# Layer 3 of a four-layer kernel: the first product on dequantised input, the convolution's operand parts taken from PSUM

## What was changed

The scale of a token is now multiplied into the 8-bit input before the transposes, in fp32; the transposed input is split in a high and a low fp32r part, and the first product takes four passes (two parts, two halves of the features) with its weights in fp32r. The product that spread the scale, and the scaling after the first product, are gone. The high part of a chunk is copied from PSUM by ScalarE, and its low part is a subtraction on VectorE that reads PSUM; GpSimd has no part in it. Normalisation and gamma and beta are two fused operations per tile in place of three passes. The largest hidden value is taken in three pieces instead of two. The put-back is in two halves with `turn_largest` between them, and the order of the steps of every engine is new: the second product and `turn_input` stand before the last two convolutions. The buffer `raw` of layer 2 lies in `y_all`.

```diff
-                wq=[hold.sb(f"wq{i}", [P, KD * HID], BF16) for i in range(2)],
+                wq=[hold.sb(f"wq{i}", [P, KD * HID], (F32R, BF16)[i]) for i in range(2)],
...
-        raw = sb("raw", [P, KD * HID])
+        raw = y_all[:, 0:2, :, 2 * D:4 * D].rearrange("p j q n -> p (j q) n")
...
                 if at == 14:
                     settle()
-                    wst(nc.vector.tensor_scalar(raw[:], raw[:], ROUND, 1.0, ALU.subtract, ALU.min))
+                    wst(nc.vector.tensor_scalar(raw, raw, ROUND, 1.0, ALU.subtract, ALU.min))
                 if at == 15:
                     settle()
-                    wst(nc.vector.tensor_scalar(wq[i][:], raw[:], -1.0, None, ALU.max))
+                    wst(nc.vector.tensor_scalar(wq[i][:, :].rearrange("p (a n) -> p a n", a=2 * Q), raw, -1.0, None, ALU.max))
...
-            def lower_hidden(b, c):
-                pool.wait_ge(hc_hi, HC * b + c + 1)
-                nc.gpsimd.tensor_tensor(hc_part[:, 1, c % RING, :, :], hc[:, c % RING, :, :], hc_part[:, 0, c % RING, :, :].bitcast(F32),
-                                        ALU.subtract).then_inc(hc_lo, 1)
-
...
-                for c in range(6):
-                    if b is not None:
-                        lower_hidden(b, c)
-                    if o is not None and c >= 2:
-                        times_scale(o, c + 2)
+                ahead = f is not None and not is_last(f)
+                if ahead:
+                    lower_results(f + 1, 0)
+                    lower_results(f + 1, 1)
+                if o is not None:
+                    for c in range(HC // 2, HC):
+                        times_scale(o, c)
                 if f is not None:
                     pool.wait_ge(ve_ready, f + 1)
                     nc.gpsimd.tensor_tensor(small[:, 1, :], small[:, 0, :], neghalf[:], ALU.pow).then_inc(rs_ready, 1)
-                if b is not None:
-                    lower_hidden(b, 6)
-                if f is not None and not is_last(f):
-                    lower_results(f + 1, 0)
-                if b is not None:
-                    lower_hidden(b, 7)
-                if f is not None and not is_last(f):
-                    lower_results(f + 1, 1)
+                if ahead:
                     lower_results(f + 1, 2)
-                if f is not None:
-
-                    pool.wait_ge(dq_ready, f + 1)
-                    nc.gpsimd.tensor_tensor(diag[:], ident[:, :].unsqueeze(1).to_broadcast([P, TILES, P]),
-                                            small[:, 6, :].unsqueeze(2).to_broadcast([P, TILES, P]), ALU.mult).then_inc(diag_ready, 1)
-                if f is not None and not is_last(f):
                     lower_results(f + 1, 3)
 
...
-                act.wait_ge(hc_ready, HC * b + c + 1)
+                act.wait_ge(hc_done, HC * b + c + 1)
                 if c >= RING:
                     act.wait_ge(cv_done, HC * b + c - RING + 1)
-                nc.scalar.copy(hc_part[:, 0, c % RING, :, :], hc[:, c % RING, :, :]).then_inc(hc_hi, 1)
+                nc.scalar.copy(hc_part[:, 0, c % RING, :, 1:S + 1], bank[c % 2][:].rearrange("p (q n) -> p q n", q=Q)).then_inc(hc_hi, 1)
 
...
-                    upper_results(f + 1)
-                if b is not None:
                     gate(b, 5)
                     upper_hidden(b, 7)
+                if f is not None:
+                    for k in range(KD):
+                        act.wait_ge(xt_done, KD * f + k + 1)
+                        nc.scalar.copy(xh_part[:, 0, k, :], bank[6 + k][:]).then_inc(xhi_ready, 1)
                 if b is not None:
                     gate(b, 6)
                     gate(b, 7)
-                if f is not None:
-                    act.wait_ge(qt_done, f + 1)
-                    nc.scalar.copy(qt[:], bank[7][:].bitcast(BF16)).then_inc(qt_ready, 1)
-                    act.wait_ge(rb_done, f + 1)
-                    nc.scalar.copy(rb[:], bank[6][:]).then_inc(rb_ready, 1)
                 if o is not None:
 
                     for q in range(Q):
...
-            def scaled(b, c):
-
-                dve.wait_ge(hc_done, HC * b + c + 1)
-                if c >= RING:
-                    dve.wait_ge(cv_done, HC * b + c - RING + 1)
-                nc.vector.tensor_tensor(hc[:, c % RING, :, 1:S + 1], bank[c % 2][:].rearrange("p (q n) -> p q n", q=Q),
-                                        rb[:, :].rearrange("p (q n) -> p q n", q=Q), ALU.mult).then_inc(hc_ready, 1)
+            def lower_hidden(b, c):
+                dve.wait_ge(hc_hi, HC * b + c + 1)
+                nc.vector.tensor_tensor(hc_part[:, 1, c % RING, :, 1:S + 1], bank[c % 2][:].rearrange("p (q n) -> p q n", q=Q),
+                                        hc_part[:, 0, c % RING, :, 1:S + 1].bitcast(F32), ALU.subtract).then_inc(hc_lo, 1)
 
...
-            def normalize(f):
+            def center_and_scale(f):
+                dve.wait_ge(ln_in, 64 * f + 64)
+                for i in range(TILES):
+                    step(nc.vector.scalar_tensor_tensor(u[:, i, :], u[:, i, :], mv[:, i, 0:1], gamma[:, i // HT, :], ALU.subtract, ALU.mult))
+
+            def normalize_and_shift(f):
                 dve.wait_ge(rs_ready, f + 1)
+                settle(f)
                 for i in range(TILES):
-                    step(nc.vector.tensor_scalar(u[:, i, :], u[:, i, :], mv[:, i, 0:1], small[:, 1, i:i + 1], ALU.subtract, ALU.mult))
-
-            def scale_and_shift(f):
+                    step(nc.vector.scalar_tensor_tensor(u[:, i, :], u[:, i, :], small[:, 1, i:i + 1], beta[:, i // HT, :], ALU.mult, ALU.add))
+
+            def input_scale(f):
                 settle(f)
-                dve.wait_ge(ln_in, 64 * f + 64)
-                u4 = u[:, :, :].rearrange("p (q h) d -> p q h d", q=Q)
-                for i, (w, op) in enumerate(((gamma, ALU.mult), (beta, ALU.add))):
-                    nc.vector.tensor_tensor(u4, u4, w[:, :, :].unsqueeze(2).to_broadcast([P, Q, HT, D]), op).then_inc(gb_ready, 1)
-                    dve.wait_ge(gb_ready, 2 * f + i + 1)
-
-            def input_scale(f):
-                step(nc.vector.tensor_reduce(small[:, 2, :], u, AX_X, ALU.max, apply_absolute_value=True))
-                settle(f)
+                nc.vector.tensor_reduce(small[:, 2, :], u, AX_X, ALU.max, apply_absolute_value=True).then_inc(gb_ready, 1)
+                dve.wait_ge(gb_ready, f + 1)
                 step(nc.vector.tensor_scalar(small[:, 3, :], small[:, 2, :], 1e-5, None, ALU.max))
                 settle(f)
                 step(nc.vector.reciprocal(small[:, 4, :], small[:, 3, :]))
+                step(nc.vector.tensor_scalar(small[:, 6, :], small[:, 3, :], wstat[:, 0, 3:4], None, ALU.mult))
                 settle(f)
                 step(nc.vector.tensor_scalar(small[:, 5, :], small[:, 4, :], 127.0, None, ALU.mult))
-
-                nc.vector.tensor_scalar(small[:, 6, :], small[:, 3, :], wstat[:, 0, 3:4], None, ALU.mult).then_inc(dq_ready, 1)
                 settle(f)
 
             def eight_bit_input(f):
                 for i in range(TILES):
                     step(nc.vector.tensor_scalar(u[:, i, :], u[:, i, :], small[:, 5, i:i + 1], ROUND, ALU.mult, ALU.add))
-                assert m[0] == LN
                 settle(f)
-                nc.vector.tensor_scalar(all_of(qi), all_of(u), ROUND, None, ALU.subtract).then_inc(qi_ready, 1)
+                for i in range(TILES):
+                    nc.vector.tensor_scalar(u[:, i, :], u[:, i, :], ROUND, small[:, 6, i:i + 1], ALU.subtract, ALU.mult).then_inc(xq_ready, 1)
+                assert m[0] == LN, m[0]
+
+            def lower_input(f):
+                for k in range(KD):
+                    dve.wait_ge(xhi_ready, KD * f + k + 1)
+                    nc.vector.tensor_tensor(xh_part[:, 1, k, :], bank[6 + k][:], xh_part[:, 0, k, :].bitcast(F32), ALU.subtract).then_inc(xlo_ready, 1)
 
             HALF = HC // 2
-            SOON = 3
-
...
-            def largest(b, late):
-
-                chunks = slice(SOON, HC) if late else slice(0, SOON)
+            PARTS = (slice(0, 3), slice(3, 6), slice(6, HC))
+            JOINS = 4
+
+            def largest(b, part):
+                chunks = PARTS[part]
                 dve.wait_ge(s_ready, HC * b + chunks.stop)
-                nc.vector.tensor_reduce(all_of(tops[late]), s[:, chunks, :].rearrange("p c n -> p n c"), AX_X, ALU.max,
+                if part == 2:
+                    dve.wait_ge(th_ready, JOINS * b + 3)
+                nc.vector.tensor_reduce(all_of(tops[min(part, 1)]), s[:, chunks, :].rearrange("p c n -> p n c"), AX_X, ALU.max,
                                         apply_absolute_value=True).then_inc(th_ready, 1)
-                if late:
-                    dve.wait_ge(th_ready, 2 * b + 2)
-                    nc.vector.tensor_tensor(tops[0][:], tops[0][:], tops[1][:], ALU.max).then_inc(top_ready, 1)
+
+            def join(b, part):
+                dve.wait_ge(th_ready, JOINS * b + 2 * part)
```

(168 more changed lines are left out.)

38 lines of the change are left out of this document (12 added, 26 removed).

## What the kernel has to compute

```python
def _L3_cond_ref(hidden_states, language_ids, W1, b1, W2, b2, gamma, beta):
    h = jnp.einsum('bsh,bha->bsa', hidden_states, w1) + b1[language_ids][:, None, :]
    h = jax.nn.relu(h)
    adapted = jnp.einsum('bsa,bah->bsh', h, w2) + b2[language_ids][:, None, :]
    x = hidden_states + adapted
    mean = jnp.mean(x, axis=-1, keepdims=True)
    var = jnp.mean(jnp.square(x - mean), axis=-1, keepdims=True)
    normed = (x - mean) * jax.lax.rsqrt(var + LN_EPS)
    return normed * gamma[language_ids][:, None, :] + beta[language_ids][:, None, :]

def _L3_ffn_ref(x, w1, conv_w, conv_b, w2):
    def act_quant(x):                      # 8 bits, one scale per token
        scale = 127.0 / jnp.clip(jnp.max(jnp.abs(x), axis=-1, keepdims=True), 1e-05)
        return jnp.clip(jnp.round(x * scale), -128, 127) / scale
    def weight_quant(w):                   # -1, 0 or 1, one scale per matrix
        scale = 1.0 / jnp.clip(jnp.mean(jnp.abs(w)), 1e-05)
        return jnp.clip(jnp.round(w * scale), -1, 1) / scale
    def bit_linear(x, w):                  # act_quant(x) @ weight_quant(w).T
        ...
    h = bit_linear(x, w1)                  # 256 -> 1024
    h = depthwise_conv1d(h.transpose(0, 2, 1), conv_w, conv_b)   # 3 taps along the tokens
    h = h.transpose(0, 2, 1)
    h = jax.nn.silu(h)
    return bit_linear(h, w2)               # 1024 -> 256

x = x + _L3_ffn_ref(_L3_cond_ref(x, ...), ...)
```

## Baseline

| what | value |
|---|---|
| median of three runs | 1511.63 us (1505.23 to 1512.08) |
| span of the profiled execution | 1503.9 us |
| TensorE (PE) busy | 1230.2 us, 82% |
| VectorE (DVE) busy | 1074.8 us, 71% |
| ScalarE (ACT) busy | 590.0 us, 39% |
| GpSimd (POOL) busy | 481.6 us, 32% |

### Its profile

How to read it: one execution, slowest core, us unless ns; L and a number is a source line. 1 busy time by engine, 2 the same in 40 slices (tenths; PEclk the granted TensorE clock), 3 DMA queues, 4 the chain that set the end, 5 groups by cost and what they waited for, 6 DMA issues and landing times. The chain is left out here.

```text
span 1503.9 us, 19479 instructions
## 1 busy us (share of the span) xinstructions
PE 1230.2 (82%) x6058; PEld 921.9 (61%) x6058; DVE 1074.8 (71%) x1962; ACT 590.0 (39%) x1048; POOL 481.6 (32%) x386
## 2 busy tenths in 40 slices
PE   1889999999999998673698999998387777777864
PEld 1567676767676766451387888887265545555643
DVE  6777777777777773527768755554558899889885
ACT  2134343434343434333554555555142333233420
POOL 3130404040404030311431333330343454446442
PEclk9989999999999999795699999999698899999997
DMA  4323030303030211001202111100422210221000
GB/s 137 99 57 99 15 113 14 112 14 112 14 112 15 70 35 50 15 15 66 83 30 85 57 57 56 56 29 3 120 54 60 74 50 31 73 63 35 14 14 29
DMA packets 54823, 84.07 MB, mean 56 GB/s; under 512 B 13004, under 2 KB 45788, under 8 KB 50164
## 3 DMA queue, kind: packets, MB, share of 16 engines
q1 hardware_dynamic: 48224, 75.12, 16.2%
q10 hardware_dynamic: 6548, 8.30, 1.6%
HBM read 74.75 MB, written 8.65 MB: 55 GB/s over the span
## 5 line engine op out<-in xcount | busy, mean ns | idle before, releaser
L1929 PE MATMUL bank<-hc_part,taps 128*128 128x512 f32 x576 | 165.4, 433 | 37.2 <-ACT hc_part L1670 20.0
L1444 DVE TENSOR_TENSOR hid_lo<-hid,hid_hi 128x512 fp32r<-128x512 f32 x128 | 93.4, 734 | 97.0 <-ACT hid_hi L1346 96.8
L1929 PEld LDWEIGHTS bank<-hc_part,taps 128*128 128x128 f32 x576 | 111.4, 202 | 80.9 <-ACT hc_part L1670 24.7
L1620 POOL TENSOR_TENSOR hc_part<-hc,hc_part 128x516 fp32r<-128x516 f32 x64 | 92.2, 1446 | 187.8 <-ACT hc_part L1670 187.8
L1285 PE MATMUL bank<-w2hi,hid_hi 128*128 128x256 f32 x512 | 130.5, 287 | 4.4 <-ACT hid_hi L1346 4.4
L1345 ACT ACTIVATE hid<-bank 128x512 f32<-128x512 f32 x128 | 76.5, 597 | 137.0 <-PE bank L1268 137.0
L1285 PE MATMUL bank<-w2lo,hid_hi 128*128 128x256 f32 x512 | 129.0, 284 | 0.0
L745 PE MATMUL bank<-hg_part,wproj 128*128 128x512 f32 x384 | 116.0, 438 | 8.5 <-DVE hg_part L586 5.0
L378 POOL TENSOR_TENSOR xa_part<-y,xa_part 128x512 fp32r<-128x512 f32 x16 | 20.2, 1281 | 296.6 <-ACT xa_part L475 296.6
L413 ACT ACTIVATE hid<-bank 128x512 f32<-128x512 f32 x64 | 38.2, 596 | 195.2 <-PE bank L745 192.1
L1285 PEld LDWEIGHTS bank<-w2hi,hid_hi 128*128 128x128 f32 x512 | 98.2, 192 | 15.4 <-ACT hid_hi L1346 7.6
(11 more groups left out here) (259 smaller groups left out, 2822.4 us busy)
## 6 DMA issues: line engine op xcount, KB each, us to landing
w1raw<-in_L_ffn_w SPq DMA_DIRECT2D x8, 1024.0 KB, 5.5
w2raw<-in_L_ffn_w SPq DMA_DIRECT2D x8, 1024.0 KB, 4.8
w1e<-in_L_ffn_w SPq DMA_DIRECT2D x8, 1024.0 KB, 4.8
w2e<-in_L_ffn_w SPq DMA_DIRECT2D x8, 1024.0 KB, 4.8
places_b<-places SPq DMA_DIRECT2D x32, 256.0 KB, 4.7
xc<-in_xp SPq DMA_DIRECT2D x32, 129.0 KB, 2.2
xu<-in_xp SPq DMA_DIRECT2D x32, 128.0 KB, 2.2
xd<-in_xp SPq DMA_DIRECT2D x32, 128.0 KB, 2.3
```

The costliest lines, as they stand in the source:

```text
L1444: nc.vector.tensor_tensor(hid_lo[:, g % 2, :], hid[:, g % 2, :], hid_hi[:, g % 2, :].bitcast(F32), ALU.subtract).then_inc(lo_ready, 1)
L1620: nc.gpsimd.tensor_tensor(hc_part[:, 1, c % RING, :, :], hc[:, c % RING, :, :], hc_part[:, 0, c % RING, :, :].bitcast(F32), ALU.subtract). ...
L1929: return nc.tensor.matmul(out, lhsT, rhs, start=start, stop=stop)
```

## On the chip

The kernel now needs 3.9% less time.

The changed kernel takes 1451.14 us (median of four runs, 1450.44 to 1455.15), the kernel before, in four runs beside it, 1511.86 us (1505.23 to 1515.37): a ratio of 0.9613, 95% interval 0.9587 to 0.9639, 60.7 us less by the medians. The profiled execution spans 1449.0 us, the one before 1503.9 us; that is near the fastest run of the kernel before (1505.23 us), so the two profiles lie 54.9 us apart and not 60.7.

The account below looks back on a forecast made before the run. Rounds bound by VectorE before; after, VectorE and TensorE at 42 us each plus 3 to 4 us of waits give 45.8 us, 5.6 less. Six full rounds give 34 us, 36 in all: 1511.6 to 1476 us, range 1457 to 1500.

Parts of the forecast that it names:

- VectorE's work, 42 us a round: Layer 3, full round: VectorE's busy time was to fall from 46.2 us to about 42 us.
- The fused norm: VectorE, full round: norm passes of together 6.7 us become eight operations at 0.48 us, 3.8 us; 2.9 us gained.
- GpSimd's lighter list: GpSimd loses its low parts, 12 us a round, so VectorE's operations were to get shorter by some 3 us.
- TensorE's work, 42 us a round: Layer 3, full round: TensorE, busy 39.6 us, was to reach about 42 us with sixteen more products.
- Waits, 3 to 4 us a round on top of 42: Full round: waits of 3 to 4 us on two engines at 42 us, giving about 45.8 us.
- half of TensorE's waits in the convolution: TensorE waited 6.5 us a round in the convolution; about half of that was to go.
- the three-piece maximum: VectorE, full round: taking the maximum in three pieces was to gain perhaps 1 us.
- The rounds that are not full and the set-up, 2 us gained on balance: Short rounds and tail gain a few us; slower set-up and layer 2's laid-out weights take a few back.
- The rival of a slower kernel, bound by TensorE's four passes and a longer input chain: Both new loads uncovered on the round's critical chain: 1.5 us more in each of ten rounds, 1527 us; slower: chance 0.06.

## Looking back

### Why the prediction was wrong

The prediction named 1476 us with a range of 1457 to 1500, and the kernel took 1451.1 us: the way was right, the size too small. It rested on VectorE's work, TensorE's work and the waits in a full round, and on the rounds that are not full. It put a full round at 45.8 us; measured were 43.1, and 2.7 us in each of six full rounds are 16 of the 25 us that it missed.

- **VectorE's work, 42 us a round: right in the sum, by terms that cancelled.** Measured 41.95 us, from 46.18. The fused norm was to gain 2.9 us. It costs 5.4 us and not 3.8, as its first half runs beside GpSimd at 995 ns an operation; the price of 0.48 us came from an instruction with an operand in PSUM. With the norm put back to three passes VectorE was busy only 0.5 us more. The gain from GpSimd's lighter list was put at 3 us. With nothing changed in the kernel before but the subtractions that make the hidden chunks' low parts, moved from GpSimd to VectorE, 6.3 us came off VectorE's other instructions. In the change part of that is spent again: the 8-bit conversions went from 8.4 to 5.1 us, while the scaling of the hidden values (3.7 to 5.2 us) and the comparison of places (0.74 to 1.43 us each) now meet GpSimd's remaining work. That the sum came out is luck in part.
- **TensorE's work, 42 us a round: near.** Measured 40.4 us, of which the first product has 9.8 (thirty-three records), the estimate being 9.1.
- **Waits, 3 to 4 us a round on top of 42: this step failed.** VectorE waits 1.6 us in a round, where it waited 5.2. The prediction expected half of TensorE's waits in the convolution to stay, and took the three-piece maximum for a saving of 1 us of work. None of the convolution's waits stayed in the round read, and the three pieces save the 1 us and also keep 3.0 us of waiting out of the new order: with the maximum in two pieces VectorE idles 4.6 us, a full round takes 47.2 us and the kernel 1484.0 us.
- **The rounds that are not full and the set-up, 2 us gained on balance: somewhat too small.** Six full rounds at the 8.3 us by which one got shorter are 50 of the 54.9 us between the two profiles, which leaves about 5 us for the rest. The last 6 us or so of the miss are in the kernel before itself: its median in the comparison (1511.9 us) lies that much above the execution that was profiled.
- **The rival of a slower kernel, bound by TensorE's four passes and a longer input chain: did not occur.** With the second product and the turning of the input put back at the end of the round the kernel still took 1459.4 us, and with the two passes over the input's low part left out of the first product 1454.2 us.

The main cause of the measured outcome is that VectorE's list sets the pace of layer 3's rounds, before and after, and that the change shortens its work and its waits by about as much: 46.2 to 42.0 us busy and 5.2 to 1.6 us idle in one round. That its work sets the pace is shown by load: eight subtractions a round on GpSimd whose result nobody reads, 11.5 us in all, lengthened VectorE's same instructions by 7.8 us and the round by 7.7 us, and the kernel took 1509.9 us, all of the gain lost. This load stands at other places than the old low parts did, so it doesn't measure their share. For the waits: the maximum put back to two pieces, with 3.0 us of waiting and 1.0 us of work a round, loses 0.0209 of the time before (ratio 0.9822 against 0.9613), more than half of the gain. The fused norm and the place of the second product carry 0.0070 and 0.0045, and parts undone singly need not add up. Of the four waits that VectorE had before, 2.1 us for the first products, 0.8 us for the spread scale, 1.3 us for the transposed maximum and 0.5 us for GpSimd's power, two came back in part or whole when a step was undone: 1.6 us for the input, with the second product and the turning of the input put back at the end of the round, and 0.5 us for the power, with the norm in three passes. What removed the other two was not tried singly, nor was the split of the put-back.

VectorE is not the only limit. The changed kernel's rounds took 42.4 us at a granted clock of 1.00 and 43.6 us at 0.96, with VectorE busy 41.7 and 41.9 us: 1.2 us of the round go with TensorE's clock, and which of the two follows the other was not tried. With the two passes over the input's low part left out the clock was 0.92 throughout. So that run shows that fewer products bring no gain in this kernel, but not that TensorE's work is without effect at a given clock.

### What to carry to other kernels

Where VectorE bounds a stage, count GpSimd's instructions that run beside its SBUF-reading ones towards VectorE's own time, here 7.8 us for 11.5 us; subtractions with an operand in PSUM, and a reduction, escaped that. Price a reduction by when its last input comes: cut it so that only a small piece remains behind the last chunk and the rest fills time in which the engine waits. Work given to an engine with room can be free: leaving sixteen of the added products out again brought nothing, though at a lower granted clock (0.92 against 0.96 and 1.00). A sum of work that comes out right does not make its terms right: check them singly.

### What the runs showed of the hardware

- VectorE and GpSimd took turns: an operation of 128x256 with two operands in SBUF took 478 ns, and 1452 ns with GpSimd's subtractions running, about the 1.4 us of one of them. Either can be the one held: beside the pass with gamma (1.22 us, GpSimd working) a subtraction of GpSimd took 2.21 us. Subtractions with one operand in PSUM stayed at 682 to 684 ns, and a reduction of 128x2560 took 4.72 us beside GpSimd and 4.68 without.
- The reduction over chunks costs more by the element when it takes five: 1.27 us for 1024 elements, 1.90 us for 1536 (both 1.24 ns an element), 4.68 us for 2560 (1.83 ns). In the last round of the kernel before it took 4.46 us. Why was not tried.
- The granted clock of TensorE differed between rounds of one execution, and the rounds with it: 42.4 us at 1.00 (the upper level, 2.4 GHz, throughout) and 43.6 us at 0.96. VectorE's busy time in them was 41.66 and 41.93 us. With the two passes over the input's low part left out of the first product, where TensorE idled 6.3 us of 44.2, it was 0.92, and the transposes of 128x128 behind its longest wait took 428 ns on the mean against 280: sixteen products of together 4.9 us less took 2.5 us off its busy time.
